# Attention's batch end: even heads copied under their mask by ScalarE, odd heads added by VectorE

## The diff under test

`otmp` holds the even heads' half alone, in two buffers by the batch's parity. After the exponential of the pair's first tile, ScalarE copies the even half of `ps_o` under its mask column. VectorE, at the place in its order where it was before, waits for that copy and does one instruction: odd half times its mask column, plus the copy. TensorE's first product of the next batch waits for this instruction.

```diff
-        otmp = sbuf("otmp", [P, KD, HQ, L])
+        otmp = sbuf("otmp", [P, 2, KD, L])
 ...
+            def take_even_heads(n):
+
+                even_heads = ps_o[:, 0:KD * HQ * L].rearrange("p (c i l) -> p c i l", c=KD, i=HQ)[:, :, 0, :]
+                act.wait_ge(pv_done, whole_after(n))
+                if n >= 2:
+                    act.wait_ge(o_read, n - 1)
+                nc.scalar.activation(otmp[:, n % 2, :, :], even_heads, ACT.Copy, scale=sb["qmask"][:, 0:1]).then_inc(o_even, 1)
 ...
                 exponential(2 * i)
+                for n in ends(i):
+                    take_even_heads(n)
                 for n, c in splits_of(i):
                     split(n, c)
 ...
             put_bias(PAIRS - 1)
+            for i in range(PAIRS, PAIRS + 4):
+                for n in ends(i):
+                    take_even_heads(n)
 ...
                 if t == 0 and n:
-                    pe.wait_ge(o_masked, n)
+                    pe.wait_ge(o_read, n)
 ...
             def take_output(n):
 
-                o = ps_o[:, 0:KD * HQ * L].rearrange("p (c i l) -> p (c i) l", c=KD, i=HQ)
-                dve.wait_ge(pv_done, whole_after(n))
-                if n:
-                    dve.wait_ge(o_read, n)
-                nc.vector.tensor_tensor(
-                    otmp[:, :, :, :].rearrange("p c i l -> p (c i) l"), o,
-                    sb["qmask"][:, :].unsqueeze(2).broadcast_to([P, KD * HQ, L]), ALU.mult).then_inc(o_masked, 1)
-                dve.wait_ge(o_masked, n + 1)
-                nc.vector.tensor_reduce(a["oT"][:, :, n * L:(n + 1) * L],
-                                        otmp[:, :, :, :].rearrange("p c i l -> p c l i"), AX_X, ALU.add)\
-                    .then_inc(o_read, 1)
+                odd_heads = ps_o[:, 0:KD * HQ * L].rearrange("p (c i l) -> p c i l", c=KD, i=HQ)[:, :, 1, :]
+                dve.wait_ge(o_even, n + 1)
+                nc.vector.scalar_tensor_tensor(out=a["oT"][:, :, n * L:(n + 1) * L], in0=odd_heads,
+                                               scalar=sb["qmask"][:, 1:2], in1=otmp[:, n % 2, :, :],
+                                               op0=ALU.mult, op1=ALU.add).then_inc(o_read, 1)
```

More of the change, by code:

```diff
@@ L466, in attention @@
         pv_done = sem("pv_done")
-        o_masked = sem("o_masked")
+        o_even = sem("o_even")
         o_read = sem("o_read")
@@ L520, in outputs_of, with ends @@
             return late
+        def ends(i):
+            return [tile(g)[0] for g in outputs_of(i - 1) if tile(g)[1] == NT - 1]
         SSM_AT, CLEAR_AT = 5, 3
@@ L730, in take_output @@
             def take_output(n):
-                o = ps_o[:, 0:KD * HQ * L].rearrange("p (c i l) -> p (c i) l", c=KD, i=HQ)
-                dve.wait_ge(pv_done, whole_after(n))
-                if n:
-                    dve.wait_ge(o_read, n)
-                nc.vector.tensor_tensor(
-                    otmp[:, :, :, :].rearrange("p c i l -> p (c i) l"), o,
-                    sb["qmask"][:, :].unsqueeze(2).broadcast_to([P, KD * HQ, L]), ALU.mult).then_inc(o_masked, 1)
-                dve.wait_ge(o_masked, n + 1)
-                nc.vector.tensor_reduce(a["oT"][:, :, n * L:(n + 1) * L],
-                                        otmp[:, :, :, :].rearrange("p c i l -> p c l i"), AX_X, ALU.add)\
-                    .then_inc(o_read, 1)
-            def ends(i):
-                return [tile(g)[0] for g in outputs_of(i - 1) if tile(g)[1] == NT - 1]
+                odd_heads = ps_o[:, 0:KD * HQ * L].rearrange("p (c i l) -> p c i l", c=KD, i=HQ)[:, :, 1, :]
[3 more added lines that the diff above has]
+                                               op0=ALU.mult, op1=ALU.add).then_inc(o_read, 1)
             for i in range(PAIRS + 4):
```

## The program it belongs to

```python
# cross attention of one perceiver layer; N=16 batches, L=64 queries, S=1601 keys, H=16 heads of D=16
q = (queries @ Wq + bq).reshape(N, L, H, D)
k = (keys @ Wk + bk).reshape(N, S, H, D)
v = (values @ Wv + bv).reshape(N, S, H, D)
sm = jnp.einsum('nlhd,nshd->nlhs', q, k) / math.sqrt(D)
sm = jax.nn.softmax(sm, axis=1)          # over the 64 queries
attn = jnp.einsum('nlhs,nshd->nlhd', sm, v).reshape(N, L, H * D)
return attn @ Wo + bo
# a state-space layer and a mixture of experts follow
```

## The kernel as it stood

| | |
|---|---|
| time, median of 3 runs | 1540.8 us (1539.8 to 1541.08) |
| span of the profiled execution | 1519.6 us |
| attention's batch ends | 16, from 90.8 us to 682.9 us |
| mask product, median of 16 | 414 ns |
| reduction into `oT`, median of 16 | 428 ns |
| busy share of the span: TensorE, VectorE, ScalarE, GpSimd | 88%, 85%, 77%, 73% |

### Its profile

The page is one execution under the profiler, slowest core; times in us unless marked ns, Lnnn a source line. Parts: engine busy times, 40 slices in busy tenths (PEclk is TensorE's granted clock), DMA queues, the critical chain, the costliest instruction groups (busy, mean ns, idle before and its releaser), DMA issues. The chain is left out here.

```text
span 1519.6 us, 34485 instructions
## 1 busy us (share of the span) xinstructions
PE 1339.1 (88%) x12560; PEld 1001.5 (66%) x12560; DVE 1291.7 (85%) x1894; ACT 1163.9 (77%) x2975; POOL 1107.2 (73%) x1092
## 2 busy tenths in 40 slices
PE   5999999999999999978777777777777899999995
PEld 5888888888888888755333333333333678888884
DVE  4899999999999999987699999999999645666664
ACT  5888888888888888754699999999999235555552
POOL 2988888888888888754299999999999351443431
PEclk9999999999999999999899999999999999999998
DMA  4223131111111111005654110200000026888994
GB/s 135 59 74 103 45 85 49 39 46 38 46 44 38 48 42 31 2 2 132 163 89 80 17 32 1 35 14 1 2 1 1 1 68 261 311 303 308 307 310 139
DMA packets 106866, 132.99 MB, mean 88 GB/s; under 512 B 43274, under 2 KB 97617, under 8 KB 103256
## 3 DMA queue, kind: packets, MB, share of 16 engines
q1 hardware_dynamic: 96872, 61.61, 16.7%
q0 software_dynamic: 9840, 69.36, 12.8%
HBM read 110.47 MB, written 14.49 MB: 82 GB/s over the span
## 5 line engine op out<-in xcount | busy, mean ns | idle before, releaser
L565 POOL TENSOR_TENSOR half<-prob 128x512 f32<-128x512 f32 (+1 forms) x208 | 266.9, 1283 | 91.8 <-ACT prob L602 89.4
L597 ACT ACTIVATE prob<-ps_s,mx 128x64 f32<-128x64 f32 (+1 forms) x1040 | 239.1, 339 | 98.5 <-DVE prob L708 98.5
L1372 DVE TENSOR_TENSOR state<-ps_u,state 128x1024 f32<-128x1024 f32 x252 | 297.3, 1219 | 7.1 <-POOL state L1235 3.1
L701 DVE TENSOR_REDUCE mx<-ps_s 128x16 f32<-128x1024 f32 (+1 forms) x208 | 253.0, 1216 | 13.8 <-PE ps_s L648 12.3
L1330 PE MATMUL ps_y<-state,cz 128*32 128x256 f32 x2048 | 247.8, 384 | 1.8 <-DVE zs L1352 1.0
L648 PE MATMUL ps_s<-qbd,kT 64*128 64x256 f32 (+1 forms) x1664 | 221.1, 395 | 14.7 <-ACT prob L597 12.7
L708 DVE TENSOR_TENSOR prob<-ps_s,mx 128x192 f32<-128x192 f32 (+3 forms) x416 | 198.4, 518 | 7.2
L648 PEld LDWEIGHTS ps_s<-qbd,kT 64*128 64x128 f32 (+1 forms) x1664 | 147.8, 182 | 67.1 <-issue 38.5
L1330 PEld LDWEIGHTS ps_y<-state,cz 128*32 128x32 f32 x2048 | 109.1, 110 | 106.3 <-issue 30.0
L1312 PE MATMUL ps_u<-x_rows,b_diag 48*128 48x256 bf16 x1024 | 79.4, 275 | 112.0 <-DVE state L1372 105.0
L602 ACT ACTIVATE prob<-prob 128x704 f32<-128x704 f32 (+1 forms) x208 | 173.8, 836 | 0.0
(11 more groups left out here) (263 smaller groups left out, 3413.2 us busy)
## 6 DMA issues: line engine op xcount, KB each, us to landing
raw<-in_ctxT_dram SPq DMA_DIRECT2D x80, 268.0 KB, 2.8
x_rows<-ssm_x SPq DMA_DIRECT2D x96, 64.0 KB
raw<-in_ctxT_dram SPq DMA_DIRECT2D x16, 261.0 KB, 2.8
b_diag<-blank SPq DMA_DIRECT2D x2, 2048.0 KB, 8.9
slot_rows<-blank SPq DMA_DIRECT2D x1, 3483.0 KB, 15.4
xg<-slot_rows SPq DMA_DIRECT2D x27, 128.0 KB, 4.9
ssm_x<-xp SPq DMA_DIRECT2D x6, 384.0 KB, 3.9
back<-y_slots SPq DMA_DIRECT2D x8, 256.0 KB, 4.5
```

Of the source, the lines that this page charges most:

```text
L565: pool.tensor_tensor(half[0:rows, :, :], prob[0:rows, g % SLOTS, :, 0:L // 2], prob[0:rows, g % SLOTS, :, L // 2:L], ALU.add).then_inc(hal ...
L597: ins = nc.scalar.activation(prob[0:rows, g % SLOTS, h, :], part[:, h, :], ACT.Exp, bias=mx[0:rows, g % 2, h:h + 1])
L701: nc.vector.tensor_reduce(mx[0:rows, g % 2, :], part, AX_X, ALU.max, negate=True)\
L1372: nc.vector.tensor_tensor(h, flat(ps_u[k % 2][:, :, :]), h, ALU.add).then_inc(state_ready, 1)
```

## Measured

Run time went up by 1.1%.

The changed kernel takes 1556.63 us (median of 4 runs, 1555.54 to 1558.57) against 1540.61 us for the kernel before (4 runs, one more than the table above has): 16.0 us slower, ratio 1.0111 with a 95% interval of 1.0096 to 1.0126, which is 14.8 to 19.4 us. (The quotient of the two medians is 1.0104, inside that interval.)

A forecast was written before the change was run, and what follows sets the result against it. The prediction took VectorE to bound the attention stage: 15 pauses of 1.26 us made 19 us, less 3 us repaid by TensorE, so 1540.8 + 16 = 1557 us, 8 times in 10 between 1549 and 1563.

The forecast's parts named there:

- VectorE sets the pace in attention: Attention stage, 200 to 400 us: VectorE busy 192.87 of 200 us, so lengthening its sequence mostly lengthens the kernel.
- ScalarE's copy fits in its idle time: Attention batch ends: ScalarE's added copy, taken as 0.38 us, fits in its idle time.
- The shorter work gives back 0.5 us per end: VectorE at batch ends: old pair costs 0.80 us, new instruction estimated 0.3 us, so busy time gives back 0.5 us.
- The next maximum starts 1.26 us later: VectorE at 15 batch ends: waiting for ScalarE's copy behind the exponential delays the next maximum 1.26 us, 19 us in all.
- TensorE gets ahead during the pause and 3 us come back: Attention batch ends: TensorE gets ahead while VectorE pauses, repaying 3 us, mostly out of 12.3 us of VectorE's idle time.
- The 12.3 us of VectorE's idle time: VectorE's idle time before its 208 maxima that ended with TensorE's scores; said to hold most of what TensorE can repay.
- The sum: Whole kernel: 19 us of pauses less 3 us repaid is 16 us, 1540.8 + 16 = 1557 us.
- The rival: the copy is done before VectorE arrives, and 7.5 us are gained: Batch ends: no wait, only shorter work counts, 15 x 0.5 = 7.5 us less, 1533 us; faster by over 0.2%: 0.06.

## Review

### Why the prediction was right

The kernel became 16.0 us slower, and the main cause is that VectorE stands still at each batch end until ScalarE's copy of the even heads is done. That copy comes behind the whole exponential in ScalarE's order. VectorE's wait is 1.54 us, its gap between subtraction and next maximum grew from 0.72 to 1.81 us, and this happened at 15 ends: 16.4 us. The wait follows from the place of the copy and not from the new instruction: with the copy merely put ahead of the exponential the wait was gone and the kernel took 1533.67 us, against 1538.87 us for the kernel before in runs on the same chip. With the old VectorE instructions and only this wait added it took 1565.54 us.

- *VectorE sets the pace in attention.* Right in this direction. A delay of VectorE's chain passed through whole: with the wait added to the old instructions alone, each of 15 ends was 1.68 us longer, 25.2 us in sum, and the kernel took 26.7 us more (interval 20.3 to 29.9). When instead only TensorE's first product of the next batch was held, by 1.31 us and more at 5 ends, and ScalarE had a copy of 0.42 us more at each end, the kernel took 1538.76 us against 1538.87. So the prediction's other statement, that ScalarE's copy fits in its idle time, was right too.
- *The shorter work gives back 0.5 us per end.* Nearly right. Without any wait the gap is 0.18 us where it was 0.72, so 0.54 us. The new instruction took 0.35 us, where 0.3 was estimated, and the next maximum started 0.26 us after it did. (The row of 732 ns that the estimate started from is a mean over widths of 488, 496 and 504; the 504-element instructions alone took 735.)
- *The next maximum starts 1.26 us later.* The direction was right and the size too large: 1.09 us. The prediction put the copy behind the exponential's end; it started 0.13 us before that end (380.81 against 380.94 us). From the copy's end to VectorE's start it was 0.04 us (381.20 to 381.24), where 0.09 was taken from another pair of engines. The copy's 0.39 us was met (0.38 estimated).
- *TensorE gets ahead during the pause and 3 us come back.* This step failed. Nearly nothing came back, 0.3 us of 16.4: the maxima fall behind by about 1.07 us at each end and stay there until the next, and VectorE's wait for scores between 100 and 660 us went from 4.4 us to 4.8. The 12.3 us of VectorE's idle time that were to repay it lay for the most part outside the steady stretch (4.4 us between 100 and 660 us), and even those 4.4 us did not shrink.
- *The sum.* 18.9 - 3 = 16 us was predicted and 16.0 measured, but out of two misses that cancel: the pause was about 2.5 us too large in sum (15 x 0.17), the recovery nearly 3 us. The wait was foreseen rightly; that the number was met to within 1 us is luck.
- *The rival: the copy is done before VectorE arrives, and 7.5 us are gained.* It did not happen in the changed kernel, where the copy starts only when the exponential is all but done. With the copy moved ahead it did, and gave 5.2 us (interval 3.1 to 7.4). In that kernel's trace TensorE's scores came last behind 7 of the 15 ends and took back the 0.54 us gained there.

The Trainium skill, "PSUM — Partial Sum Buffer", section "Engine vs sequencer instructions", states that the queues of ScalarE and VectorE are strict first in, first out. The trace agrees: placed behind the exponential, the copy started 0.13 us before that instruction's recorded end, though its data was there much sooner, since placed ahead of the exponential it started 0.58 us before VectorE's subtraction did (368.18 against 368.76 us).

The Trainium skill, "PSUM — Partial Sum Buffer", section "PSUM bank collisions raise a hardware error", says that two engines may not access one bank in the same quadrant (a group of 32 partitions) at one time, reads included. VectorE's product with the odd half of `ps_o` and ScalarE's copy of the even half read the same bank, so by that rule some order between them is needed even when neither uses the other's data. No run here shows a collision.

### What to carry to other kernels

A shorter instruction that waits for another engine costs what stands ahead of the releaser in that engine's order, so read where the releaser will be queued before you count what the instruction saves. Here the same instructions were worth +16 us or -5 us by the place of one of them: put the helper's share into time in which it already waits (here ScalarE's 0.80 us before the exponential), ahead of the work that depends on the waiting engine. And a pace-setting engine is not symmetric: in this kernel a delay passed whole, but a gain only as far as the next engine allowed, which was TensorE behind 7 of 15 ends.

### What the runs showed of the hardware

ScalarE's copy of 128 x 128 out of PSUM took 0.39 us (median of 16) behind the exponential and 0.45 us (median of 16) where it stands behind ScalarE's copy of the bias `bv` into `ps_v`, as its tile's rows tell. The first is of the kernel after:

```profile
L614 ACT ACTIVATE otmp<-ps_o,qmask x16: 367/390/392, 93.9 to 701.2; 128x128 f32<-128x128 f32 x16
```

and the second of the kernel with the copy ahead:

```profile
L614 ACT ACTIVATE otmp<-ps_o,qmask x16: 367/452/456, 90.0 to 680.0; 128x128 f32<-128x128 f32 x16
```

In both, the copy starts before the instruction ahead of it has ended (0.13 and 0.16 us of overlap at one batch's end), so the longer one need not cost more; why it is longer was not tried. Instructions of one engine overlap like this on VectorE too: the next maximum started 0.26 us after an instruction that the profile gives 0.35 us.
